# Selective-scan block on one core: contraction of the states in double slots, and x transposed by VectorE

### What is the reference?

```python
xr, gate = jnp.split(x @ W_in.T, 2, axis=-1)          # x: (4, 1024, 512), d_inner 1024, d_state 16
xr = xr + t_emb[:, None, :]
xc = silu(causal_conv(xr, W_conv, 4 taps) + b_conv)
xn = layernorm(xc) * ln_g + ln_b
Bm, Cm, dt = jnp.split(xn @ W_xproj.T, 3, axis=-1)
dt = jnp.tanh(dt @ W_dt.T + b_dt) * 0.01
Ad = 1.0 + dt * A                                     # A = -tanh(A_log)
Bd = Bm * jnp.minimum(norm(xn), 1.0)
def step(h, inputs):                                  # h: (batch, 16, 1024), 1024 steps in time
    ad, bd, xt, ct = inputs
    h = jnp.clip(h * ad[:, :, None] + bd[:, :, None] * xt[:, None, :], -10.0, 10.0)
    yt = jnp.einsum('bd,bdh->bh', ct, h)
    return (h, yt)
y = ys + D * xn
out = x + (y * silu(gate)) @ W_out.T
```

### Which lines change?

The ring `g` gets nine places for eight. TensorE contracts two slots (eight steps) one behind the other at every eighth step, where it contracted one at every fourth; VectorE waits for the first of the two before it overwrites the oldest place. TensorE's transposes of x and ScalarE's copy of them are gone. Four DMAs load x in pieces of 32 elements (128 bytes), so that 32 x 32 blocks stand where VectorE's block transposes, one of 128 x 128 behind each of the first four `w` of a chunk, put them into place. Some TensorE work moves by one or two steps, and the output uses one buffer, stored in the same chunk. The job numbers of the bank `a_bank` follow.

```diff
-RING = 8
+RING = 9
-XR0_AT, XR1_AT, OUT_AT = (5, 6, 7, 8), (14, 15, 16, 17), (10, 11, 12, 14, 18, 19, 20, 22)
-GATE0_AT, GATE1_AT = (23, 24, 26, 27), (28, 30, 31, 31)
+XR0_AT, XR1_AT, OUT_AT = (5, 6, 7, 8), (14, 15, 16, 17), (10, 11, 12, 13, 18, 19, 20, 22)
+GATE0_AT, GATE1_AT = (23, 25, 26, 27), (28, 29, 30, 31)
...
-        o_sb = [sb(f"o_sb{i}", [P, DM]) for i in range(2)]
+        o_sb = sb("o_sb", [P, DM])
...
-            sp.dma_start(x_in[:, :], x[:, 0:T, :]).then_inc(x_loaded, DMA)
+            def x_groups(at):
+
+                src = x[:, at, :].rearrange("b t (c a i) -> a t c b i", a=4, c=KC)
+                for a in range(4):
+                    sp.dma_start(x_in[32 * a:32 * a + 32, :].rearrange("p (c b i) -> p c b i", c=KC, b=B), src[a]).then_inc(x_loaded, DMA)
+
+            x_groups(slice(0, T))
...
-                if has(k, 2, NCH):
-                    if has(k, 3, NCH):
+                if has(k, -3, NCH - 5):
+                    sp.wait_ge(xt_ready, turned)
+                    x_groups(bass.ds(at_next, T))
+                if has(k, 1, NCH):
+                    if has(k, 2, NCH):
                         sp.wait_ge(stored, stored_before)
-                    sp.dma_start(out[:, bass.ds(at_back, T), :], o_sb[kp][:, :]).then_inc(stored, DMA)
-                if has(k, -3, NCH - 5):
-                    sp.wait_ge(a_full, turned)
-                    sp.dma_start(x_in[:, :], x[:, bass.ds(at_next, T), :]).then_inc(x_loaded, DMA)
+                    sp.wait_ge(out_ready, k0)
+                    sp.dma_start(out[:, bass.ds(at_prev, T), :], o_sb[:, :]).then_inc(stored, DMA)
...
-            def x_transpose(k):
-
-                open_a(k, A_XT)
-                if at(k, -3):
-                    pe.wait_ge(vecs_loaded, VECS * DMA)
-                pe.wait_ge(x_loaded, (k + 4) * DMA)
-                for c in range(KC):
-                    mm = pe.transpose(a_bank[:, TOK * c:TOK * c + TOK], x_in[:, P * c:P * c + P], ident_s[:, :])
-                mm.then_inc(a_full, 1)
...
-                    mm = pe.matmul(y_ps[32 * c:32 * c + 32, :], cw[grp][:, 32 * s:32 * s + 32], g[:, t % RING, :],
+                    mm = pe.matmul(y_ps[32 * c:32 * c + 32, :], cw[grp][:, 32 * s:32 * s + 32], g[:, (k * T + t) % RING, :],
...
                     if t == 0 and back:
+                        contract(k - 1, SLOTS - 2)
                         contract(k - 1, SLOTS - 1)
-                    if t % 4 == 0 and t > 0 and scan:
+                    if t % 8 == 0 and t > 0 and scan:
+                        contract(k, t // 4 - 2)
                         contract(k, t // 4 - 1)
...
-                    if t == 3 and front1:
-                        x_transpose(k)
...
-                    if t == 11 and front2b:
+                    if t == 9 and front2b:
                         to_channels(k, np_, 0)
...
-                    if t == 18 and front2b:
+                    if t == 20 and front2b:
                         to_channels(k, np_, 1)
...
-            def x_out(k, k3):
-
-                act.wait_ge(a_full, job_a(k, A_XT) + 1)
-                act.activation(x_t[k3][:, :, :].rearrange("p a b -> p (a b)"), a_bank[:, :], ACT.Copy).then_inc(xt_ready, 1)
-                act.wait_ge(xt_ready, k + 4)
-                act.sem_inc(a_free, 1)
...
+            def x_turn(k, c):
+
+                if c == 0:
+                    dve.wait_ge(x_loaded, (k + 4) * (4 * DMA))
+                    if has(k, 0, NCH):
+                        dve.wait_ge(b_full, job_b(k - 1, B_GATE1) + 1)
+                turn = dve.transpose(x_t[k % 3][:, c, :], x_in[:, P * c:P * c + P])
+                if c == KC - 1:
+                    turn.then_inc(xt_ready, 1)
...
-                    dve.scalar_tensor_tensor(out=w[:, :], in0=g[:, (t - 1) % RING, :], scalar=par[kp][:, 0, t:t + 1],
+                    dve.scalar_tensor_tensor(out=w[:, :], in0=g[:, (k * T + t - 1) % RING, :], scalar=par[kp][:, 0, t:t + 1],
                                              in1=xb[t % XB][:, :], op0=ALU.mult, op1=ALU.add).then_inc(x_used, 1)
+                    if t < KC and has(k, 0, NCH - 4):
+                        x_turn(k, t)
                     if has(k, 0, NCH - 3):
                         between(k, kp, (t, 0))
                     dve.wait_ge(x_used, k * T + (t + 1))
-                    dve.tensor_scalar(g[:, t % RING, :], w[:, :], LIM, -LIM, ALU.min, ALU.max).then_inc(clipped, 1)
+                    if t % 8 == 1 and not (first and t == 1):
+                        dve.wait_ge(y_batch, k * SLOTS + t // 4 - 1)
+                    dve.tensor_scalar(g[:, (k * T + t) % RING, :], w[:, :], LIM, -LIM, ALU.min, ALU.max).then_inc(clipped, 1)
```

More of the change, by code:

```diff
@@ L38 @@
 XK = XROWS * 4 * B
-XR0_AT, XR1_AT, OUT_AT = (5, 6, 7, 8), (14, 15, 16, 17), (10, 11, 12, 14, 18, 19, 20, 22)
-GATE0_AT, GATE1_AT = (23, 24, 26, 27), (28, 30, 31, 31)
+XR0_AT, XR1_AT, OUT_AT = (5, 6, 7, 8), (14, 15, 16, 17), (10, 11, 12, 13, 18, 19, 20, 22)
+GATE0_AT, GATE1_AT = (23, 25, 26, 27), (28, 29, 30, 31)
 V_BCONV, V_G, V_B, V_D, V_TEMB, V_ALL = TAPS, TAPS + 1, TAPS + 2, TAPS + 3, TAPS + 4, TAPS + 4 + B
-A_TOK1, A_XT, A_BK0, A_SEL, A_BK1, A_GATE0, A_UT = range(7)
+A_TOK1, A_BK0, A_SEL, A_BK1, A_GATE0, A_UT = range(6)
 B_TOK0, B_XR0, B_XR1, B_GATE1 = range(4)
@@ L53, in job_a @@
     if isinstance(k, int):
-        if k == -3:
-            return 0
         if k == -2:
-            return 4 if place == A_UT else 1 + (A_XT, A_TOK1).index(place)
+            return 2 if place == A_UT else 0
         if k == -1:
-            return 3 if place == A_SEL else 5 + (A_TOK1, A_XT, A_BK0, A_BK1, A_GATE0, A_UT).index(place)
-        if k == NCH - 3:
-            return 7 * k + 11 + (A_TOK1, A_BK0, A_SEL, A_BK1, A_GATE0, A_UT).index(place)
+            return 1 if place == A_SEL else 3 + (A_TOK1, A_BK0, A_BK1, A_GATE0, A_UT).index(place)
         if k == NCH - 2:
-            return 7 * k + 10 + (A_BK0, A_SEL, A_BK1, A_GATE0).index(place)
-    return k * 7 + (11 + place)
+            return 6 * k + 8 + (A_BK0, A_SEL, A_BK1, A_GATE0).index(place)
+    return k * 6 + (8 + place)
 def job_b(k, place):
@@ L382, in one @@
                 np_ = (kp + 1) % 2
-                front1, front2b = has(k, -3, NCH - 4), has(k, -1, NCH - 2)
+                front2b = has(k, -1, NCH - 2)
                 def val(v):
@@ L389, in one @@
                 k1, k2, pairs = val(k - 1), val(k + 2), val(k * PAIRS + 1)
-                stored_before = val((k - 2) * DMA)
+                stored_before, k0 = val((k - 1) * DMA), val(k)
                 by_h = [val(k * 2 + (3 + h)) for h in range(2)]
                 by_third = [val(k * 3 + (5 + h)) for h in range(2)]
-                turned = val(job_a(k, A_XT) + 1) if front1 else None
-                at_back, at_prev, at_next = val((k - 2) * T), val((k - 1) * T), val((k + 4) * T)
+                turned = val(k + 4)
+                at_prev, at_next = val((k - 1) * T), val((k + 4) * T)
                 if front2b:
@@ L421, in _ @@
             chunks(sp, one)
-            sp.wait_ge(stored, DMA * (NCH - 1))
-            sp.wait_ge(out_ready, NCH)
-            sp.dma_start(out[:, S - T:S, :], o_sb[(NCH - 1) % 2][:, :]).then_inc(stored, DMA)
             sp.wait_ge(stored, DMA * NCH)
@@ L584, in chunk_zero @@
             def chunk_zero():
-                x_transpose(-3)
+                pe.wait_ge(vecs_loaded, VECS * DMA)
                 channel_rows()
@@ L596, in chunk_zero @@
                 project_in(y_ps, early_full[1], x_t[0], 1)
-                x_transpose(-2)
                 weight_sums()
@@ L616, in chunk_two @@
                 raw_stats(-1)
-                x_transpose(-1)
                 open_b(-1, B_XR0)
@@ L746, in turned_out, with product_out @@
                 act.activation(y_sum[:, :, :].rearrange("p a t -> p (a t)"), o_ps[:, :], ACT.Copy).then_inc(y_turned, 1)
-            def product_out(k, kp):
+            def product_out(k):
                 act.wait_ge(o_full, k * 3 + 3)
-                if has(k, 2, NCH):
-                    act.wait_ge(stored, (k - 1) * DMA)
-                act.activation(o_sb[kp][:, :], o_ps[:, :], ACT.Copy).then_inc(out_rows, 1)
+                if has(k, 1, NCH):
+                    act.wait_ge(stored, k * DMA)
+                act.activation(o_sb[:, :], o_ps[:, :], ACT.Copy).then_inc(out_rows, 1)
             def gates(k, quad, chunk_par):
@@ L885, in chunk_zero @@
             def chunk_zero():
-                x_out(-3, 0)
                 channel_rows()
@@ L894, in chunk_zero @@
                 act.wait_ge(taps_free[1], 1)
-                tap_products(-3, 1, y_ps, early_free[1], 0, 2)
-                x_out(-2, 1)
-                tap_products(-3, 1, y_ps, early_free[1], 2, 4)
+                tap_products(-3, 1, y_ps, early_free[1])
                 silu(0, 0, cv)
@@ L924, in chunk_two @@
                 raw_copy(k)
-                x_out(k, 2)
                 deviation(k)
@@ L958, in one @@
                     raw_copy(k)
```

(18 more changed lines are left out.)

### What did one profiled run look like?

How to read it: one execution, slowest core, us unless ns; L and a number is a source line. 1 busy time by engine, 2 the same in 40 slices (tenths; PEclk the granted TensorE clock), 3 DMA queues, 4 the chain that set the end, 5 groups by cost and what they waited for, 6 DMA issues and landing times.

```text
span 1484.0 us, 30338 instructions
## 1 busy us (share of the span) xinstructions
PE 1409.6 (95%) x9696; PEld 861.2 (58%) x9696; DVE 1344.6 (91%) x2540; ACT 957.9 (65%) x2407; POOL 1000.9 (67%) x955
## 2 busy tenths in 40 slices
PE   6679999999999999999999999999999999998884
PEld 6555655566566655656655666665556666654331
DVE  5599999999999999999999999999999999999993
ACT  4776677766667677666767766677776666774100
POOL 2246777777778777777787777777777777775222
PEclk8899999999999999999999999999999999999997
DMA  6333233333323233333323333332333332323300
GB/s 209 66 60 62 57 63 63 81 69 71 80 62 65 63 75 72 68 80 65 66 63 71 75 70 76 71 64 64 66 80 67 73 78 61 64 56 72 73 15 21
DMA packets 155782, 103.07 MB, mean 69 GB/s; under 512 B 74736, under 2 KB 142576, under 8 KB 155520
## 3 DMA queue, kind: packets, MB, share of 16 engines
q1 hardware_dynamic: 155648, 101.34, 31.7%
HBM read 23.71 MB, written 8.39 MB: 22 GB/s over the span
## 4 chain that ended last, share of the span: by engine, by line
PE 85%; DVE 9%; ACT 2%; issue 2%; POOL 1%; DMA 0%; POOLq 0%; SPq 0%; DVEq 0%; ACTq 0%
PE b_bank L444 23%; PE y_ps L480 15%; PE o_ps L503 15%; PE xb L465 12%; PE a_bank L444 8%; DVE w L1169 5%; PE o_ps L517 4%; DVE g L1174 3%; PE a_bank L549 2%; PE o_ps L496 2%; PE b_bank L528 1%; PE a_bank L528 1%; PE a_bank L457 1%; ACT taps L776 1%; PE o_ps L579 0%
## 5 line engine op out<-in xcount | busy, mean ns | idle before, releaser
L1169 DVE SCALAR_TENSOR_TENSOR w<-g,par,xb 128x512 f32<-128x512 f32 x1024 | 764.7, 747 | 54.3 <-PE xb L465 16.4
L1174 DVE TENSOR_SCALAR g<-w 128x512 f32<-128x512 f32 x1024 | 478.0, 467 | 25.8
L444 PEld LDWEIGHTS b_bank<-x_t,w_in_s 128*128 128x128 f32 x2944 | 349.3, 192 | 88.1 <-issue 85.7
L444 PE MATMUL b_bank<-x_t,w_in_s 128*128 128x128 f32 x2944 | 386.2, 281 | 1.7 <-ACT taps L776 0.9
L480 PE MATMUL y_ps<-g,cw 128*32 128x512 f32 x2048 | 276.6, 612 | 3.6 <-DVE g L1174 3.4
L503 PE MATMUL o_ps<-w_out_s,yg 128*128 128x512 f32 x512 | 274.6, 631 | 3.4 <-POOL yg L1214 3.4
L776 ACT ACTIVATE taps<-b_bank,vec_s 128x128 f32<-128x128 f32 x960 | 254.9, 418 | 20.7 <-PE b_bank L444 20.6
L465 PE MATMUL xb<-xs,uw 64*128 64x512 bf16 x1024 | 225.1, 436 | 19.4 <-DVE w L1169 19.3
L465 PEld LDWEIGHTS xb<-xs,uw 64*128 64x128 bf16 x1024 | 73.3, 140 | 178.2 <-issue 80.8
L1205 POOL TENSOR_TENSOR y_sum<-y_sum,d_xn 128x512 f32<-128x512 f32 x64 | 94.3, 1473 | 115.1 <-DVE w L1169 94.0
L444 PEld LDWEIGHTS a_bank<-x_t,w_in_s 128*128 128x128 f32 x1024 | 126.5, 195 | 53.0 <-issue 50.3
(11 more groups left out here) (114 smaller groups left out, 1601.8 us busy)
## 6 DMA issues: line engine op xcount, KB each, us to landing
xs<-parts SPq DMA_DIRECT2D x512, 128.0 KB
x_in<-x_d SPq DMA_DIRECT2D x32, 256.0 KB
uw<-u_turned SPq DMA_DIRECT2D x512, 4.0 KB
x_res<-x_d SPq DMA_DIRECT2D x32, 256.0 KB
out_d<-o_sb SPq DMA_DIRECT2D x32, 256.0 KB
w_in_s<-w_in_d SPq DMA_DIRECT2D x4, 512.0 KB, 7.9
w_in_s<-w_in_d SPq DMA_DIRECT2D x1, 2048.0 KB, 15.6
w_out_s<-w_out_d SPq DMA_DIRECT2D x1, 2048.0 KB, 19.6
```

Of the source, the lines that this page charges most:

```text
L444: mm = pe.matmul(bank[:, TOK * s:TOK * s + TOK], w_in_s[:, c, col0 + chan(jh):col0 + chan(jh) + P], src[:, c, :], start=(c == 0), stop=(c ...
L1169: dve.scalar_tensor_tensor(out=w[:, :], in0=g[:, (t - 1) % RING, :], scalar=par[kp][:, 0, t:t + 1], in1=xb[t % XB][:, :], op0=ALU.mult, op ...
L1174: dve.tensor_scalar(g[:, t % RING, :], w[:, :], LIM, -LIM, ALU.min, ALU.max).then_inc(clipped, 1)
```

### How long did it take before?

| what | value |
|---|---|
| time of the kernel (median of 3) | 1484.92 us |
| the profiled execution: its own time / its span | 1485.92 us / 1484.0 us |
| busy: TensorE, VectorE, ScalarE, GpSimd | 95%, 91%, 65%, 67% |
| one chunk in the steady part (700.52 to 743.55 us, from one `rstd` to the next) | 43.03 us |
| in stretches of 43.00 us there: TensorE busy, VectorE busy | 43.00 us, 40.6 us |
| share of the chain of waits: TensorE, VectorE | 85%, 9% |
| one undisturbed step of VectorE (703.63 to 704.88 us); from the start of `w` to that of its clip | 1.24 us; 0.78 us |
| the same where an 80-element operation stands between (from 697.28 us) | 0.87 us to the clip |
| `w` (mean), clip (mean; the shortest are 0.43 us) | 747 ns, 467 ns |
| `shift`, a VectorE operation on 128 x 1, at the time of a GpSimd operation (mean of 22) | 1242 ns |
| granted TensorE clock, mean; in the steady part | 0.976; 1.00 |
| DMA: mean busy share of the queues' engines | 32% |

### Faster or slower?

The edit cost 5.4% of the run time.

The changed kernel takes 1565.39 us (median of 4 runs, 1563.64 to 1565.56) against 1485.13 us before: ratio 1.054, 95% interval 1.0521 to 1.0554. It is slower by 80 us. The first `w` starts at 87.5 us for 87.0 us before, the last one at 1536.8 us for 1458.0 us, so practically all of it (78.3 us) lies in the 1024 steps of the recurrence.

The account below looks back on a forecast made before the run. TensorE was taken to set the pace at 43.0 us a chunk, VectorE close behind at 42.6 us. 28 chunks at about 1.85 us more (52 us) plus 3 us for the first load gave 1536 us, range 1479 to 1546 us.

Parts of the forecast that it names:

- TensorE saves 1.2 us a chunk, 0.44 us for the transposes and 0.2 us for each of four pairs of slots: TensorE, steady chunks: dropping four transposes of x and pairing slots takes it from 43.0 to 41.8 us a chunk.
- VectorE alone holds the chunk at 42.6 us, so TensorE's saving buys 0.4 us at most: VectorE, steady chunks: it waits for TensorE only about 0.4 us a chunk, so alone it holds 42.6 us.
- The transposes themselves cost about 0.1 us each: VectorE between w and clip: four transposes of 128 elements, about 0.1 us each, alone give 43.0 us, no change.
- At steps 1 and 3 the clip falls behind GpSimd and waits 1.2 us, less 0.2 us each for later clips, in 28 chunks: Steps 1 and 3: the transpose puts the clip behind GpSimd's 1.5 us addition; 2.0 us a chunk in all.
- No other clip is held up, and the pairs of slots cost VectorE nothing: Rest of the chunk: the sum held no hold-up outside steps 1 and 3 and no VectorE cost for the pairs.
- 2.0 us become 1.85 us a chunk, and the sum 1536 us: Total: after 2.0 us of hold-ups, 28 chunks at about 1.85 us more are 52 us; likeliest 1536 us.
- 3 us for the first load of x in small pieces: Launch start: the first load of x, in 128-byte pieces ahead of the weights, adds 3 us.
- The strongest way to the other side, that the clip still gets in ahead of GpSimd, with 1477 us: Steps 1 and 3: clip stays ahead, transposes nearly hide, VectorE's 42.7 us gives about 1477 us; faster 0.25.

### Why was the prediction wrong?

Slower was forecast, and the main mechanism was named; the time, 1536 us with a range to 1546 us, was too low against 1565.39 us. The main cause of the outcome is that the transpose between `w` and the clip lets a GpSimd operation, released by the end of the same `w`, start ahead of the clip, and the clip then ends only after it. In 24 of the 32 chunks the clips of steps 0, 1 and 3 went from 0.43 us to 1.05, 1.49 and 1.49 us. With the four transposes moved behind the clip, and nothing else changed, the kernel took 1499.54 us; with two operations of 0.29 us between `w` and the clip whose result nobody reads, the old kernel went from 1486.11 to 1523.77 us.

- *TensorE saves 1.2 us a chunk, 0.44 us for the transposes and 0.2 us for each of four pairs of slots.* The size fits where the work itself is counted. In one steady chunk the contraction keeps TensorE busy for 7.70 us for 8.53 us, and the bank that held the transposes for 6.84 us for 7.25 us, 1.24 us together. But TensorE as a whole was busy for 42.8 us a chunk for 43.03 us (42.6 us with the transposes behind the clip), not for the 41.8 us that were forecast, and no run let TensorE set the pace. What the saving is worth in pace is not shown. In the chain of the changed kernel two slots stand as one piece of 1.90 us, where a single one took 1.00 us:

```profile
722.96 0.37 PE xb L455 x2
723.33 1.98 PE b_bank L444 x16
725.37 0.37 PE xb L455 x2
725.74 1.90 PE y_ps L470 x16
727.87 1.50 DVE g L1170
```

- *VectorE alone holds the chunk at 42.6 us, so TensorE's saving buys 0.4 us at most.* Right in the main: the changed kernel got back 0.30 us of that wait in step 19, and the kernel with the transposes behind the clip all of it. The saving has a use once the transposes are better placed: with them behind the clip and single slots again, the first transpose waited 0.74 us for TensorE, and the kernel took 1504.24 us.
- *The transposes themselves cost about 0.1 us each.* Near enough: with the transposes behind the clip, steps 0, 1 and 3 take 1.35, 1.31 and 1.31 us for 1.24 us, and step 2 is as before.
- *At steps 1 and 3 the clip falls behind GpSimd and waits 1.2 us, less 0.2 us each for later clips, in 28 chunks.* Right in size: 1.18 us and 1.18 us more, 0.11 and 0.18 us less in steps 2 and 4. But it happened in 24 chunks. In four more GpSimd started late enough for the clip to stay 0.02 to 0.03 us ahead of it, transpose and all. Over the launch steps 1 to 4 cost 49.5 us, where 28 times 2.0 us are 56 us.
- *No other clip is held up, and the pairs of slots cost VectorE nothing.* This is the step that failed: the sum put both at nothing and gave no reason. At step 0 another GpSimd operation, the last third of the low parts of x, is released by the end of the same `w`; the prediction looked at steps 1 and 3 only. It costs 0.73 us a chunk. And at step 25 the clip has the new wait for the first of two slots. TensorE comes 0.45 us late there, because 1.0 us of gate product stands ahead of the contraction, and GpSimd's addition of the residual gets in. With that quarter of the gate product one step later, and nothing else changed, step 25 fell from 2.42 to 1.24 us, and the kernel took 1552.39 us. With the hold-ups that it spares in steps 26 and 27 this place costs 0.62 us a chunk. Over the launch step 0 is 20.8 us longer and steps 25 to 27 are 19.5 us longer, 40 us together. The forecast fell short by 29 us, since its other terms came out some 11 us below the 51 us that it stated.
- *2.0 us become 1.85 us a chunk, and the sum 1536 us.* Neither is accounted for: 1485 us and the stated terms of 52 and 3 us give 1540 us, still outside what was measured.
- *3 us for the first load of x in small pieces.* Too much for that: the first `w` starts 0.5 us later. The first chunk is 3.4 us longer than before, but its rows show waits for TensorE, not for the load: 1.96 us ahead of the first transpose and 2.03 us at step 25.
- *The strongest way to the other side, that the clip still gets in ahead of GpSimd, with 1477 us.* The order did come out so in chunks 1, 2, 3 and 28, and these are still 0.2 to 0.5 us longer than before, since the wait at step 25 is there. Nor was the kernel faster where the clip was ahead in steps 0, 1 and 3 of nearly every chunk, with the transposes behind it: 1499.54 us.

The Trainium skill, "SBUF — State Buffer", section "SBUF: two separate sides", calls the ports that VectorE and GpSimd share an exclusive lock: of a GpSimd operation and a VectorE operation that needs them, whichever starts first holds them for the whole instruction. The traces agree: a start 0.07 us behind GpSimd makes a clip of 1.49 us, one 0.04 us ahead a clip of 0.43 us. The section "Who interferes with whom" of that page of the Trainium skill says that an instruction with at most one SBUF input outside the two-port modes does not contend. The transpose agrees with this, 0.30 us with and without GpSimd beside it, and so does `w`, which reads one of its two tiles from PSUM and takes 0.70 to 0.75 us in every step of every kernel here.

### What carries over to other kernels?

Where the end of one operation releases both the next VectorE operation and one of GpSimd, their order can hang on very little: here on 0.04 us in 24 chunks, where 0.14 us were enough to keep it. It is worth nearly a whole GpSimd operation. Put nothing between the two on VectorE, neither an operation nor a wait, at a step where GpSimd is released; what must be added goes behind the operation that wants the port. A hold-up that is taken away may be paid in the steps behind it, or move to the next wait that has no slack, so count the whole chunk, and price work off the busiest engine by what its taker has to spare.

### What did the runs show that was not expected?

Taking away a wait of 0.45 us together with the 1.19 us clip behind it gained 0.60 us a chunk, and doing the same on top of the better placed transposes lost 0.47 us a chunk (43.33 to 43.80 us).

TensorE's granted clock fell for a few microseconds in ten of the chunks 4 to 27 of the changed kernel, mostly in every second one, at step 5 or 6. In this list of stretches of one such chunk the columns are the stretch, the length, busy us of TensorE, of its weight loads, of VectorE, ScalarE and GpSimd (with instructions), the granted clock as a share of 2.4 GHz, the DMA share and GB/s:

```profile
546.00:550.00 4.00, 2.43 (x19) 1.86 (x18) 3.86 (x7) 1.62 (x4) 1.74 (x2) 1.00 0.57 114
550.00:554.00 4.00, 3.23 (x16) 3.01 (x17) 3.90 (x10) 0.78 (x2) 1.09 (x3) 0.66 0.56 108
554.00:558.00 4.00, 4.00 (x31) 2.11 (x31) 3.96 (x8) 1.52 (x2) 2.82 (x3) 0.91 0.56 114
558.00:562.00 4.00, 4.00 (x16) 1.79 (x14) 3.79 (x7) 3.83 (x16) 3.73 (x4) 1.00 0.31 37
```

TensorE had been idle for 1.6 of the 4 us before, behind the held-up clips; a mean of 0.66 is a mixture of 2.4 and 1.2 GHz. The chunks between have the same idle time at that place and no fall. The fall costs a little. The ten chunks with one take 46.11 to 46.21 us and the others 45.97 to 46.05 us; the difference stands in step 19, where VectorE waits for TensorE: 1.36 to 1.48 us for 1.24 us. In the same 24 chunks of the kernel before, and of the kernel with the transposes behind the clip, the granted clock stayed at 1.00.
